# The batches' key matrices: split into two halves at the banks, turned by transfers, joined on GpSimd and VectorE

### What is the reference?

```python
def _L0_xattn_ref(q, k, v, ...):            # q: 32 x 100 x 512, k = v: 32 x 722 x 512, H = 8, D = 128
    f_q, f_k, f_v = (proj(q), proj(k), proj(v))      # layer norm, then @ w_in.T
    dots = jnp.einsum('hqnd,hqmd->hqnm', f_q, f_k)
    cosine_sim = dots / (qn[..., :, None] * kn[..., None, :])
    var_component = jnp.einsum('hqn,hqm->hqnm', q_ratio, k_ratio)
    cov_component = cosine_sim * decorr_scale
    mixed = cw * cosine_sim + vw * cov_component + ww * var_component
    out = jnp.einsum('hqnm,hqmd->hqnd', mixed, f_v)
    return out.transpose(1, 2, 0, 3).reshape(...) @ w_out.T + b_out

x = x + _L0_xattn_ref(_layernorm(x), ctx, ctx, ...)
x = x + (_layernorm(x) @ W[idx] + b[idx])            # idx from the logits
```

### Which lines change?

The float32 copy of a batch's matrices is gone. ScalarE takes the float16 high part (of twice the scaled matrix) straight from the three banks, and in six small copies the columns of sums; VectorE takes the low part from the banks and halves it. Two transposing transfers on SyncE's queue turn both halves. GpSimd subtracts the high part from its turned copy and adds the low part to its turned copy, in halves of 512 columns; VectorE joins the two results into the low operand of the last product. TensorE's eight transposes per batch are gone; a next batch's products wait also for VectorE's reads of the banks. The places of the work in the steps move with it, and in the query stage GpSimd's ratio and VectorE's reciprocal before it stand one place later. The diff leaves out the names of semaphores and the like moves for the last batch behind the key tiles.

```diff
@@ -32,6 +32,7 @@
 S_M = 2.0 ** -9
...
 S_U = 2.0 ** -10
+S_A = 2.0 * S_M
 U_SCALE = S_M * S_Q * S_U
@@ -345,10 +346,9 @@
         cv.at = at_qs
-        cv.at = at_qs
         kx = cv.f16(H * MC).rearrange("p (h m) -> p h m", h=H)
-        mh = cv.f16(HD).rearrange("p (h d) -> p h d", h=H)
-        ml = cv.f16(HD).rearrange("p (h d) -> p h d", h=H)
+        ah = cv.f16(2 * HD).rearrange("p (b h d) -> p b h d", b=2, h=H)
+        ms = cv.f32(H * 6).rearrange("p (h k) -> p h k", k=6)
         assert cv.at <= at_qc
@@ -356,19 +356,19 @@
         kl = cv.f16(2 * HD).rearrange("p (b h d) -> p b h d", b=2, h=H)
...
         cv.at = at_qch
-        msb = cv.f32(H * MC).rearrange("p (h m) -> p h m", h=H)
+        al, ahT, alT = (cv.f16(HD) for n in range(3))
         after_msb = cv.at
...
@@ -403,6 +403,13 @@
             return slice(b, b + 1)
+        def heads_of(g):
+            return slice(g * MB, min(g * MB + MB, H))
+        def half_of(v, g):
+            return v[:, g * HW:g * HW + HW]
@@ -591,6 +598,15 @@
                     sp.wait_ge(k_lo, T + 1)
...
+                def key_matrix_turn(b):
+                    sp.wait_ge(k_ah, len(MM) * b + len(MM))
+                    wait(sp, k_u, 2 * b)
+                    sp.dma_start_transpose(out=ahT.rearrange("p (h d) -> p h d", h=H),
+                                           in_=ah[:, b % 2].rearrange("p h d -> p (h d)")).then_inc(k_aht, 16)
+                    sp.wait_ge(k_alh, b + 1)
+                    sp.dma_start_transpose(out=alT.rearrange("p (h d) -> p h d", h=H), in_=al).then_inc(k_alt, 16)
                 def key_step(T):
@@ -612,9 +628,13 @@
                         key_turn(T - 2)
...
                         query_hat_turn(QT - 1)
+                    for b in ended(T - 6):
+                        key_matrix_turn(b)
                 over_tiles_of_keys(key_step)
...
                     key_turn(T)
+                    for b in ended(T - 4):
+                        key_matrix_turn(b)
@@ -635,6 +655,8 @@
                     sp.wait_ge(x_rl, half + 1)
...
                         sp.dma_start(rs[part * FR:part * FR + FR, g, :], rows_of[src, half, :]).then_inc(ld_rs[stack_of(g)], 16)
+                key_matrix_turn(NB - 1)
@@ -723,15 +745,20 @@
                     dst = ksum[:, :, one(b), :].rearrange("p h a k -> p h (a k)")
-                    nc.gpsimd.tensor_tensor(dst, msb[:, :, 0:2], msb[:, :, RC:RC + 2], ALU.add).then_inc(k_sum, 1)
+                    nc.gpsimd.tensor_tensor(dst, ms[:, :, 0:2], ms[:, :, 2:4], ALU.add).then_inc(k_sum, 1)
                     pool.wait_ge(k_sum, 2 * b + 1)
-                    nc.gpsimd.tensor_tensor(dst, dst, msb[:, :, RC + 2:MC], ALU.add).then_inc(k_sum, 1)
-                def key_m_low(b, g):
-                    hs = slice(g * HH, g * HH + HH)
-                    pool.wait_ge(k_mh, 2 * b + g + 1)
-                    nc.gpsimd.tensor_tensor(ml[:, hs, :], msb[:, hs, 2:RC], mh[:, hs, :], ALU.subtract).then_inc(k_ml, 1)
+                    nc.gpsimd.tensor_tensor(dst, dst, ms[:, :, 4:6], ALU.add).then_inc(k_sum, 1)
+                def key_turned_less_high(b, g):
+                    pool.wait_ge(k_aht, 16 * b + 16)
+                    nc.gpsimd.tensor_tensor(half_of(ahT, g), half_of(ahT, g), half_of(ah[:, b % 2].rearrange("p h d -> p (h d)"), g),
+                                            ALU.subtract).then_inc(k_d1, 1)
+                def key_lows(b, g):
+                    pool.wait_ge(k_alt, 16 * b + 16)
+                    nc.gpsimd.tensor_tensor(half_of(alT, g), half_of(alT, g), half_of(al, g), ALU.add).then_inc(k_d2, 1)
@@ -801,7 +828,6 @@
                         routed_low(i - 14)
...
                         query_parts(i - 1, 1 - k)
-                        query_ratio(i - 1, 1 - k)
                     if has(i + 2):
@@ -809,6 +835,7 @@
                         key_low(i + 2 - QT)
...
                         query_hat_low(i - 1, 1 - k)
+                        query_ratio(i - 1, 1 - k)
                     if 4 <= i < 4 + CH:
@@ -842,9 +869,13 @@
                         query_hat_low(QT - 1, LASTQ)
...
                         key_sum_out(b)
-                    for g in range(2):
-                        for b in ended(T - 5 - g):
-                            key_m_low(b, g)
+                    for b in ended(T - 4):
+                        key_turned_less_high(b, 0)
+                    for b in ended(T - 5):
+                        key_turned_less_high(b, 1)
+                        key_lows(b, 0)
+                    for b in ended(T - 6):
+                        key_lows(b, 1)
                     if T in (NKT - 4, NKT - 3):
...
@@ -948,6 +980,7 @@
                         pe.wait_ge(k_x, straddles.index(T) + 1)
...
                         wait(pe, k_mev, b)
+                        wait(pe, k_al, len(MM) * b)
                     if T == 0:
@@ -960,35 +993,23 @@
                                                 skip_group_check=True)
...
-                def key_turn_m(b, g):
-                    pe.wait_ge(k_mev, b + 1)
-                    if g == 0:
-                        wait(pe, k_uel, 2 * b)
-                        if b == 0:
-                            pe.wait_ge(corr_dve, LESS_COLUMNS[1])
-                    else:
-                        pe.wait_ge(k_sym, 2 * b + 1)
-                    for n in range(HH):
-                        last = nc.tensor.transpose(UU[:, n * D:n * D + D], msb[:, g * HH + n, 2:RC], ident[:, :])
-                    last.then_inc(k_turned, 1)
                 def key_apply(b, g):
-                    pe.wait_ge(k_ml, 2 * b + g + 1)
+                    pe.wait_ge(k_sl, 2 * b + g + 1)
                     if b == 0:
...
                         pe.wait_ge(q_ht[1], hats_turned(QT - 2))
+                        pe.wait_ge(corr_dve, LESS_COLUMNS[1])
                     if g == 0:
-                        pe.wait_ge(k_sym, 2 * b + 2)
+                        wait(pe, k_uel, 2 * b)
                     elif b < NB - 2:
...
                         h, dst = g * HH + n, products_of(b, g)[:, n * NQ:n * NQ + NQ]
-                        nc.tensor.matmul(dst, mh[:, h, :], qh[:, h, at], start=(n == 0), stop=False, skip_group_check=True)
-                        nc.tensor.matmul(dst, mh[:, h, :], ql[:, h, at], start=False, stop=False, skip_group_check=True)
-                        last = nc.tensor.matmul(dst, ml[:, h, :], qh[:, h, at], start=False, stop=(n == HH - 1), skip_group_check=True)
+                        nc.tensor.matmul(dst, ah[:, b % 2, h, :], qh[:, h, at], start=(n == 0), stop=False, skip_group_check=True)
+                        nc.tensor.matmul(dst, ah[:, b % 2, h, :], ql[:, h, at], start=False, stop=False, skip_group_check=True)
+                        last = nc.tensor.matmul(dst, ahT[:, h * D:h * D + D], qh[:, h, at], start=False, stop=(n == HH - 1), skip_group_check=True)
                     last.then_inc(k_u, 1)
@@ -1133,8 +1154,6 @@
                     if T == SPREAD_AT + 1:
...
                     for g in range(2):
-                        for b in ended(T - 3 - g):
-                            key_turn_m(b, g)
                         for b in ended(T - 6 - g):
...
@@ -1329,19 +1347,21 @@
                     act.wait_ge(k_m, products[last_of[b]] - (len(pieces[last_of[b]]) - 1))
-                    wait(act, k_ml, 2 * b)
+                    wait(act, k_u, 2 * b - 2)
+                    for g, bank in enumerate(MM):
+                        hs = heads_of(g)
+                        high = bank[:, 0:(hs.stop - hs.start) * MC].rearrange("p (h m) -> p h m", m=MC)[:, :, 2:RC]
+                        nc.scalar.activation(ah[:, b % 2, hs, :], high, ACT.Copy, scale=S_A).then_inc(k_ah, 1)
+                def key_sums_out(b):
+                    act.wait_ge(k_m, products[last_of[b]] - (len(pieces[last_of[b]]) - 1))
                     wait(act, k_sum, 2 * b)
                     for g, bank in enumerate(MM):
-                        hs = slice(g * MB, min(g * MB + MB, H))
-                        w = (hs.stop - hs.start) * MC
-                        last = nc.scalar.activation(msb[:, hs, :], bank[:, 0:w].rearrange("p (h m) -> p h m", m=MC), ACT.Copy, scale=S_M)
+                        hs = heads_of(g)
+                        sums = bank[:, 0:(hs.stop - hs.start) * MC].rearrange("p (h m) -> p h m", m=MC)
+                        nc.scalar.activation(ms[:, hs, 0:2], sums[:, :, 0:2], ACT.Copy, scale=S_M)
+                        last = nc.scalar.activation(ms[:, hs, 2:6], sums[:, :, RC:MC], ACT.Copy, scale=S_M)
                     last.then_inc(k_mev, 1)
-                def key_m_high(b, g):
-                    hs = slice(g * HH, g * HH + HH)
-                    act.wait_ge(k_sym, 2 * b + g + 1)
-                    wait(act, k_u, 2 * b - 1 + g)
-                    nc.scalar.activation(mh[:, hs, :], msb[:, hs, 2:RC], ACT.Copy).then_inc(k_mh, 1)
@@ -1476,21 +1496,18 @@
                         key_k_high(T - 1, 1)
...
```

(71 more changed lines are left out.)

### What did one profiled run look like?

The page is one execution under the profiler, slowest core; times in us unless marked ns, Lnnn a source line. Parts: engine busy times, 40 slices in busy tenths (PEclk is TensorE's granted clock), DMA queues, the critical chain, the costliest instruction groups (busy, mean ns, idle before and its releaser), DMA issues.

```text
span 1642.0 us, 38402 instructions
## 1 busy us (share of the span) xinstructions
PE 1596.4 (97%) x10831; PEld 880.4 (54%) x10831; DVE 1339.7 (82%) x5428; ACT 1215.0 (74%) x3463; POOL 1146.7 (70%) x3057
## 2 busy tenths in 40 slices
PE   5998899999999999999999999999999999999999
PEld 3443455555555555555555555555555555544444
DVE  7897988898888888888888888888888888744444
ACT  6787877787888888888888888888888888522222
POOL 6788767787777877877877778778778778522221
PEclk9999999999999999999999999999999999999999
DMA  5877853333333433333333333343333333033333
GB/s 186 175 145 146 150 104 72 76 86 74 83 78 79 85 78 84 81 82 84 80 81 82 84 78 83 81 81 85 79 82 85 78 83 70 20 100 99 96 97 96
DMA packets 344866, 150.56 MB, mean 92 GB/s; under 512 B 308322, under 2 KB 309245, under 8 KB 344656
## 3 DMA queue, kind: packets, MB, share of 16 engines
q1 hardware_dynamic: 340908, 141.30, 38.9%
q10 hardware_dynamic: 3748, 6.82, 1.1%
HBM read 67.16 MB, written 6.55 MB: 45 GB/s over the span
## 4 chain that ended last, share of the span: by engine, by line
PE 77%; POOL 10%; issue 5%; DVE 4%; ACT 2%; DMA 1%; POOLq 0%; SPq 0%; ACTq 0%; DVEq 0%
PE bank L234 19%; PE bank L236 19%; PE bank L235 19%; PE bank L957 5%; PE bank L959 5%; POOL acc_q L660 2%; POOL scratch L676 2%; PE bank L973 1%; DVE scratch L1665 1%; PE bank L1006 1%; PE bank L1015 1%; PE bank L1007 1%; DVE hb L248 1%; DMA scratch<-scratch 1%; POOL scratch L665 1%
## 5 line engine op out<-in xcount | busy, mean ns | idle before, releaser
L234 PE MATMUL bank<-wh,scratch 128*128 128x512 f16 (+1 forms) x1656 | 628.6, 380 | 13.0 <-DVE scratch L1611 4.7
L236 PE MATMUL bank<-wh,scratch 128*128 128x512 f16 (+1 forms) x1656 | 628.3, 379 | 0.0
L235 PE MATMUL bank<-wl,scratch 128*128 128x512 f16 (+1 forms) x1656 | 628.1, 379 | 0.0
L1314 ACT ACTIVATE scratch<-bank,rc 128x128 f16<-128x128 f32 (+2 forms) x1456 | 396.2, 383 | 66.5 <-DVE rc L1655 44.4
L1665 DVE SCALAR_TENSOR_TENSOR scratch<-bank,rc,scratch 128x128 f16<-128x128 f32 (+2 forms) x1456 | 389.8, 341 | 40.9 <-ACT scratch L1314 40.9
L248 DVE BATCH_NORM_STATS2 hb<-bank 128x6 f32<-128x128 f32 (+1 forms) x1656 | 345.9, 278 | 11.5 <-PE bank L236 9.4
L236 PEld LDWEIGHTS bank<-wh,scratch 128*128 128x128 f16 (+1 forms) x1656 | 165.2, 100 | 192.9 <-issue 0.8
L234 PEld LDWEIGHTS bank<-wh,scratch 128*128 128x128 f16 (+1 forms) x1656 | 165.0, 100 | 176.3 <-issue 12.8
L235 PEld LDWEIGHTS bank<-wl,scratch 128*128 128x128 f16 (+1 forms) x1656 | 165.2, 100 | 151.1 <-issue 1.0
L689 POOL TENSOR_TENSOR scratch<-xh,scratch 128x512 f16<-128x512 f32 (+1 forms) x182 | 210.5, 1156 | 21.3 <-ACT scratch L1290 21.3
L957 PE MATMUL bank<-scratch 128*128 128x132 f16 (+3 forms) x1616 | 204.5, 220 | 3.8 <-POOL scratch L711 2.6
(11 more groups left out here) (275 smaller groups left out, 2694.9 us busy)
## 6 DMA issues: line engine op xcount, KB each, us to landing
scratch<-in_ctx_dram SPq DMA_DIRECT2D x181, 256.0 KB, 2.9
scratch<-in_x_dram SPq DMA_DIRECT2D x50, 256.0 KB, 2.9
scratch<-scratch SPq DMA_TRANSPOSE x462, 2.4
out_dram<-scratch ACTq DMA_DIRECT2D x25, 256.0 KB, 2.3
qu<-in_L_xattn_w_in_dram SPq DMA_DIRECT2D x4, 512.0 KB, 7.6
qu<-in_L_xattn_w_out_dram SPq DMA_DIRECT2D x1, 2048.0 KB, 11.6
qu<-in_L_ffn_W_dram SPq DMA_DIRECT2D x1, 1024.0 KB
qu<-scratch SPq DMA_TRANSPOSE x50, 3.4
```

Of the source, the lines that this page charges most:

```text
L234: nc.tensor.matmul(bank[0:n, :], hi, w_hi, start=start, stop=False, skip_group_check=True)
L235: nc.tensor.matmul(bank[0:n, :], hi, w_lo, start=False, stop=False, skip_group_check=True)
L236: return nc.tensor.matmul(bank[0:n, :], lo, w_hi, start=False, stop=stop, skip_group_check=True)
L1314: last = nc.scalar.activation(kh[0:n, k, h, 2:RC], bank[0:n, n_h * D:n_h * D + D], ACT.Copy, scale=rc[0:n, k, h:h + 1])
```

### What were the times without the change?

| | |
|---|---|
| time, median of 3 (lowest to highest) | 1644.84 us (1644.78 to 1645.64) |
| the profiled execution: time, span | 1643.7 us, 1642.0 us |
| granted TensorE clock over the span | 0.999 |
| TensorE busy | 1596.4 us, 97% |
| VectorE busy | 1339.7 us, 82% |
| ScalarE busy | 1215.0 us, 74% |
| GpSimd busy | 1146.7 us, 70% |
| DMA queue 1, all hardware transfers | 38.9% of 16 engines' span |

### What was predicted before the run?

TensorE was taken to bound the key stage; 28.2 us saved there, partly given back by VectorE and possible transfer delays, left 12 to 28 us won, taken as 15: 1630 us, between 1614 and 1650.

### What happened to the run time?

Change in run time: +8.1%.

| | before | after |
|---|---|---|
| time, median (lowest to highest) | 1645.24 us (1644.78 to 1645.77) | 1779.31 us (1777.38 to 1781.53) |
| ratio, 95% interval | | 1.0815 (1.0796 to 1.0834) |
| profiled execution: time, span | 1643.7, 1642.0 us | 1777.4, 1775.7 us |
| key stage, first to last sum product of TensorE | 1193.5 us | 1335.6 us |

The account below looks back on a forecast made before the run.

Parts of the forecast that it names:

- has room on average: Key stage, GpSimd: four passes of 1.04 us for two of 1.12, about 1.9 us more per batch, fit its idle time.
- the comparison of busy time per batch with the period of a batch: Key stage: VectorE's busy 32.9 us of a 37.5 us batch would become 34.9 in a period of 36.6.
- at most a good half of the 28 us saved: Key stage: VectorE gains about 2.0 us per batch, reaching 37.1 us with its 2.2 us wait, so part is given back.
- the forecast saving: Key stage, TensorE: two transpose groups per batch removed, 0.44 us each, 28.2 us over 64 groups, floor near 1616.6 us.
- the delay: SyncE's queue: two transfers per batch stand among the key tiles' transfers and can delay a projection; no size given.
- The way named for the other side: Key tiles: low halves ahead of statistics delay banks and products, 0.5 us net loss per batch, 1660 us; slower 0.24.

Follow-up runs that it names:

- all small: Changed kernel with GpSimd's four passes and VectorE's low halves, halving and joins over 8 or 32 columns, transfers in full: 1642.1 us, 0.9985 of before.

### Why was the prediction wrong?

**The main cause: GpSimd's four passes per batch lengthen the steps in which they stand, and that is 96 of the 134 us.** With the passes cut from 512 to 32 columns and all else kept, the changed kernel took 1683.2 us for 1779.3. The forecast had counted them as free, as GpSimd "has room on average": two passes of about 1.1 us had become four, some 2 us more per batch (2.4 measured), and GpSimd was busy for only 158 of 200 us. The trace after shows why the average did not help. GpSimd's program is a fixed ring per key tile: variance terms, which VectorE's reciprocal waits for; the ratio and the last columns, which TensorE's sum products wait for; the low part of a tile, which the next transfer waits for. Passes of 1.15 us each put between one tile's ring and the next delay all of these, and GpSimd's free time stands elsewhere in the step, in the wait of its ratio for VectorE's reciprocal (111.9 us in 1000, up to 2.2 us at once). SyncE's wait for GpSimd's low part shows the delay: from 400 to 1400 us it is 110.5 us in the kernel before, 226.6 in the changed one and 151.1 with the passes small. Where two passes followed each other, VectorE stood 2.61 us at the join, that step of VectorE lasted 9.2 us against 6.2, and TensorE, with the 6.1 us of its tile, ran out of banks and operands: its projections waited 61.1 us in 1000 for the banks that VectorE frees, and 17.0 us with the passes small. That a long step is not made up by the short steps around it is put down here to buffers two tiles deep; no run changed their depth. The passes' removed work was 116 us, and 96 us came back: nearly one for one, on an engine that was busy 70% of the span.

The Trainium skill, page "GPSIMD Engine Reference", section "Engine selection", says that two-input elementwise work takes GpSimd about twice the time of VectorE. The trace bears out the direction: 1.15 us for 512 float16 columns of two inputs on GpSimd, 0.77 us for as many on VectorE in an operation with a scalar besides, 1.5 times.

**The place matters as much as the amount, but not as one wait.** That VectorE merely asks too early for GpSimd's result, which the trace suggests at first, explains little: when GpSimd did both passes of a half in one step, the join's wait vanished, a wait for the variance terms (52.1 us in 1000) took its place, and the kernel took 1753.9 us. With one pass per step and the same total work it took 1728.4 us: 51 us came back by the order alone, and 45 us still lie between this kernel and the one with the small passes (in their first places). The bursts of the engines stand in different steps (GpSimd's in one, VectorE's low halves in another, 8.0 us). That a step lasts as long as its fullest engine, so that such bursts add up, fits these times but was not tried by laying both bursts into one step. The step of the forecast that failed is the comparison of busy time per batch with the period of a batch, which put GpSimd's added passes at nothing; it should have been busy per step, with the chain of waits in it.

**VectorE's share was sized right in work and too small in time.** The forecast let VectorE's added work give back at most a good half of the 28 us saved, by its average over a batch. About 1.34 us for the low halves was forecast and 1.35 us measured, the halving took 0.4 to 0.5 us, and the joins 0.77 us each for a forecast 0.67. With GpSimd's passes already small, making these small as well gave 41 us, from 1683.2 to 1642.1: 1.3 us per batch for some 2.3 us of work taken out. The likely reason is that the 1.8 us of low halves and halving stand whole in one step (8.0 us), ahead of the statistics that ScalarE waits for; their place was not tried.

**TensorE's share was nearly right.** 28.2 us was the forecast saving. The kernel before without the transposes of 31 batches, 27.3 us, took 1624.4 us for 1644.7: 20.3 us. So the stage was bound by TensorE, and three quarters of what leaves it show. That the rest did not show is not explained by a run; the other engines stood close behind, VectorE's plain step was already 6.2 us beside TensorE's 6.1.

**The transfers cost 10 to 16 us, not more.** Left out of the full changed kernel, with SyncE's waits for the two halves, they gave 10 us (1769.1, a single run), and 15.6 us (1642.1 to 1626.5) once GpSimd's and VectorE's passes were small. TensorE's wait for the key tiles' transfers, in 1000 us, hardly moved in the first case (36.6 to 35.9 us) and fell from 32.5 to 17.9 in the second. The forecast named the delay and gave it no price. The transfers stand between those of two key tiles on one queue; issuing the two took 1.67 and 1.33 us, and the next load and transfers came after them:

```profile
1010.52 1.26 SPq L599 DMA_TRANSPOSE scratch<-scratch  x1
1011.88 1.67 SPq L605 DMA_TRANSPOSE scratch<-scratch  x1
1013.60 1.33 SPq L608 DMA_TRANSPOSE scratch<-scratch  x1
1014.98 0.58 SPq L626 DMA_DIRECT2D scratch<-in_ctx_dram  x1
```

**The account.** From 1779.3 us, GpSimd's passes small: 96.1 us less. VectorE's work small: 41.1 less. The transfers gone: 15.6 less, which ends at 1626.5 us, 18.7 below the kernel before measured beside it (1645.2). The order of taking them out matters, as the two prices of the transfers show.

**The way named for the other side was the wrong one.** It had VectorE's low halves ahead of the statistics as the cause of a slower kernel, 1660 us. They are a true part, within the 41 us, but the larger one, GpSimd, was not among the rivals.

**Not settled.** With all that work small and the transfers gone, the key stage is still 13.7 us longer than that of the kernel before without its transposes (1186.4 for 1172.7). ScalarE's new set of nine copies per batch, which differs between the two, was not tried alone. The query stage ends 9.6 us earlier in the changed kernel, and within 2 us at the same place in all its variants; the diff moves GpSimd's ratio and VectorE's reciprocal there, but that part was not tried alone.

### What carries over to other kernels?

Where every engine runs a fixed program per tile with buffers two tiles deep, room is not the engine's average idle time: lay the added work into the very step, and add up that step's chain for each engine. How much of a burst is paid depends on its place: here GpSimd's passes were paid with 96 of 116 us of work, and some 45 when spread one to a step, and VectorE's added work with 41 of some 75. Work taken off the bounding engine is only worth it if what replaces it fits step by step; here some 20 us were there to be won, and the kernel ended 134 us slower.

### What did the runs show of the hardware that was not expected?

One of GpSimd's small operations stretches while VectorE's join, whose two tensors both lie in SBUF, runs. L261, an operation of the variance terms, takes 0.20 us in its plain place and 0.53 us beside the join, which ran from 1032.73 to 1033.50 us (timeline of GpSimd, a plain step and the step of the join):

```profile
1025.60 0.20 POOL L261 TENSOR_TENSOR rsm<-rsm 128x8 f32<-128x8 f32 x1
...
1033.03 0.53 POOL L261 TENSOR_TENSOR rsm<-rsm 128x8 f32<-128x8 f32 x1
```

The Trainium skill, page "SBUF — State Buffer", section "Who interferes with whom", says that a two-tensor operation of VectorE with both inputs in SBUF contends with GpSimd's reads. By that rule, the trace agrees: the 0.53 us operation ends with the join. In the kernel before, without joins, the same operation took 199 to 205 ns each of the 207 times. In the changed kernel it reaches 532 ns, and with the joins (and VectorE's low halves) over a few columns it is back to at most 203 ns (duration min/median/max; changed kernel, then all small):

```profile
L261 POOL TENSOR_TENSOR rsm<-rsm x207: 198/202/532, 37.5 to 1536.6; 128x8 f32<-128x8 f32 x97, 118x8 f32<-118x8 f32 x5, 82x8 f32<-82x8 f32 x2
```

```profile
L261 POOL TENSOR_TENSOR rsm<-rsm x207: 198/201/203, 37.4 to 1401.0; 128x8 f32<-128x8 f32 x97, 118x8 f32<-118x8 f32 x5, 82x8 f32<-82x8 f32 x2
```

With one pass per step the subtracting pass took 1378 ns in the mean for 1153 in the changed kernel, and the join 855 for 768, which fits the same contention but was not isolated:

```profile
L755 POOL TENSOR_TENSOR scratch<-scratch 128x512 f16<-128x512 f16 x50 | 68.9, 1378 | 0.0
...
L1720 DVE SCALAR_TENSOR_TENSOR scratch<-scratch 128x512 f16<-128x512 f16 x50 | 42.8, 855 | 28.0 <-POOL scratch L761 28.0
```
